# A transformer stack with a mixture of experts: GpSimd's masked keys, its low weight parts, ScalarE's high parts and VectorE's router steps put in another order

### What does this kernel compute?

```
# L1_xattn: 16 heads of 16, keys and values are the context
scores = einsum("bhqd,bhkd->bhqk", q, k) * SCALE        # then the causal mask, softmax, times v
# L1_ffn
scores = softmax(x @ gate_weight.T)                     # 1024 tokens, 32 experts
group_scores = scores.reshape(T, 8, 4).max(-1);  keep the best 3 of 8 groups
topk_weight, topk_idx = top_k(scores of those groups, 6);  topk_weight /= topk_weight.sum() + 1e-20
for each expert:  y += weight * ((silu(x @ w1.T) * (x @ w3.T)) @ w2.T)
shared = silu(x @ sw1.T) * (x @ sw3.T) @ sw2.T
x = x + tanh(g) * (y + shared)
```

### Which lines change?

`rstd(2)` is cut in two: after the first half's power GpSimd makes the first unit's masked keys, then the second half's power, and the other 15 units only when all of layer 2's norm is done. In the mixture GpSimd waits for the end of the norm (`ln_ready`) and then makes the low parts of all four first weights in a row, two of which came between the shared expert's low parts; ScalarE makes the third and fourth high parts between the two halves of its `split_hi`. VectorE's tie steps (scan, sum, addition, comparison) become `router_ties` and stand behind the shared expert's third product.

```diff
@@ -623,11 +623,11 @@
                     pool.wait_ge(scaled, b + 1)
                     nc.gpsimd.tensor_tensor(X[:, b, :], X[:, b, :], tmp[:, b % 2, :], ALU.add).then_inc(x_new, 1)
 
-            def rstd(n):
+            def rstd(n, halves=(0, 1)):
 
                 if n:
                     pool.wait_ge(ln_ready, B * n)
-                for h in range(2):
+                for h in halves:
                     half = slice(h * PAIRS, (h + 1) * PAIRS)
                     pool.wait_ge(moments_ready, B * n + PAIRS * (h + 1))
                     nc.gpsimd.tensor_scalar(VE[:, half], MV[:, half, 1], LN_EPS, None, ALU.add).then_inc(vareps_ready, 1)
@@ -650,19 +650,22 @@
                 j = 4 + NT3 + i
                 nc.gpsimd.tensor_scalar(RAWD3[:, i, :], RAWD3[:, i, :], SWI[:, j:j + 1], MAGIC, ALU.mult, ALU.add).then_inc(wround_ready, 1)
 
-            def head_keys(a, keys):
+            def head_keys(a, keys, units=range(2 * B)):
 
                 pool.wait_ge(ident_ready, 9)
-                for s in range(2 * B):
+                for s in units:
                     b, k = s // 2, s % 2
                     if s >= 2:
                         pool.wait_ge(at_scores, 16 * a + s - 1)
                     src = keys[:, k, b * P:(b + 1) * P].rearrange("p (a t) -> p a t", a=1).broadcast_to([P, HT_, P])
                     nc.gpsimd.tensor_tensor(KM[:, k], src, HALFM[:].rearrange("p (h a) -> p h a", a=1).broadcast_to([P, HT_, P]), ALU.mult).then_inc(at_keys, 1)
 
-            rstd(2)
+            rstd(2, (0,))
             pool.wait_ge(x_new, 2 * B)
-            head_keys(0, CTXT)
+            head_keys(0, CTXT, range(1))
+            rstd(2, (1,))
+            pool.wait_ge(ln_ready, 3 * B)
+            head_keys(0, CTXT, range(1, 2 * B))
 
             pool.wait_ge(scales_loaded, 3 * 16)
             for row, g in ((SPR, 2), (SDR, 7), (BPR, 2)):
@@ -682,7 +685,8 @@
                 nc.gpsimd.tensor_tensor(WL[:, slot], RAWE[:, slot], WH[:, slot].bitcast(F32), ALU.subtract).then_inc(w_lo, 1)
 
             pool.wait_ge(x_new, 3 * B)
-            for j in range(2):
+            pool.wait_ge(ln_ready, 4 * B)
+            for j in range(4):
                 weights_lo(j)
 
             def shared_lo(t):
@@ -692,12 +696,8 @@
                     pool.wait_ge(down_done, t - 1)
                 nc.gpsimd.tensor_tensor(HLE[:, t % 2], HE[:, t % 2], HHE[:, t % 2].bitcast(F32), ALU.subtract).then_inc(lo_done, 1)
 
-            weights_lo(2)
-            shared_lo(0)
-            shared_lo(1)
-            weights_lo(3)
-            shared_lo(2)
-            shared_lo(3)
+            for t in range(4):
+                shared_lo(t)
 
             def pool_quad(i, last):
 
@@ -965,7 +965,10 @@
             act.wait_ge(x_new, 3 * B)
             for j in range(2):
                 weights_hi(j, 16, None)
-            split_hi(3)
+            split_hi(3, FIRST_HALF)
+            for j in range(2, 4):
+                weights_hi(j, 16, None)
+            split_hi(3, SECOND_HALF)
             for g in range(2):
                 act.wait_ge(lgT_psum, g + 1)
                 nc.scalar.activation(COMBT[:, g * NB:(g + 1) * NB], ps[0:E, 4 + g, :], ACT.Copy).then_inc(lgT_ready, 1)
@@ -975,8 +978,6 @@
                 expert_silu(t, t % 2)
                 if t:
                     expert_hi(t - 1, (t - 1) % 2, up_done, t)
-                if t % 2 == 0:
-                    weights_hi(2 + t // 2, 16, None)
             expert_hi(3, 1, up_done, 4)
             act.wait_ge(combT_psum, 1)
             nc.scalar.activation(COMBT[:], ps[0:E, 2:4, :].rearrange("p b n -> p (b n)"), ACT.Copy).then_inc(combT_ready, 1)
@@ -1421,6 +1422,8 @@
                 sixth = TOP8[:, :, TOPK - 1:TOPK].broadcast_to([P, B, E])
                 link(nc.vector.tensor_tensor(GT[:], SC[:], sixth, ALU.is_gt))
                 link(nc.vector.tensor_tensor(EQ[:], SC[:], sixth, ALU.is_equal))
+
+            def router_ties():
                 link(nc.vector.tensor_tensor_scan(PRE[:].rearrange("p b e -> p (b e)"), RUN[:], EQ[:].rearrange("p b e -> p (b e)"),
                                                   0.0, ALU.mult, ALU.add))
                 link(nc.vector.tensor_reduce(RM[:], GT[:], AX.X, ALU.add))
@@ -1458,6 +1461,7 @@
             expert_up(1, 1)
             router_experts()
             expert_up(2, 0)
+            router_ties()
             router_weights()
             expert_up(3, 1)
```

### What did one profiled run look like?

How to read it: one execution, slowest core, us unless ns; L and a number is a source line. 1 busy time by engine, 2 the same in 40 slices (tenths; PEclk the granted TensorE clock), 3 DMA queues, 4 the chain that set the end, 5 groups by cost and what they waited for, 6 DMA issues and landing times.

```text
span 707.9 us, 9896 instructions
## 1 busy us (share of the span) xinstructions
PE 603.9 (85%) x3300; PEld 438.5 (62%) x3313; DVE 511.2 (72%) x880; ACT 333.3 (47%) x524; POOL 296.4 (42%) x258
## 2 busy tenths in 40 slices
PE   5988987998588999999999999994798746599776
PEld 3556765554367888888888888873455422477453
DVE  6997768898694656666565756567789788964795
ACT  3754354777343343343333343331576528443683
POOL 4001323223233656666656666543133346510163
PEclk9998999999799999999999999997899979899996
DMA  8810004400205333334333243003000000000001
GB/s 285 302 62 30 1 1 147 179 1 1 91 0 179 126 126 105 126 126 145 124 116 126 104 146 132 33 1 89 1 1 1 1 2 0 1 1 0 1 15 46
DMA packets 26791, 52.62 MB, mean 74 GB/s; under 512 B 3218, under 2 KB 15588, under 8 KB 26372
## 3 DMA queue, kind: packets, MB, share of 16 engines
q1 hardware_dynamic: 26756, 52.17, 21.3%
HBM read 49.40 MB, written 2.76 MB: 74 GB/s over the span
## 4 chain that ended last, share of the span: by engine, by line
PE 59%; DVE 16%; ACT 7%; issue 4%; POOL 3%; ACTq 0%; DVEq 0%; POOLq 0%
PE ps L1951 25%; PE ps L1960 12%; PE ps L1855 3%; PE ps L1819 2%; PE ps L1876 2%; DVE EX L1333 2%; DVE MX L1330 2%; DVE LN L1168 2%; PE ps L1806 2%; ACT EX L932 1%; PE ps L1717 1%; PE ps L2067 1%; DVE T L1657 1%; PE ps L2057 1%; PE ps L2086 1%
## 5 line engine op out<-in xcount | busy, mean ns | idle before, releaser
L710 POOL TENSOR_TENSOR HE<-HE,CE 128x512 f32<-128x512 f32 x64 | 103.5, 1617 | 102.8 <-DVE HE L1444 96.3
L956 ACT ACTIVATE SGE<-ps 128x512 f32<-128x512 f32 x68 | 40.7, 598 | 154.7 <-PE ps L1951 154.7
L1444 DVE TENSOR_TENSOR HE<-SGE,ps 128x512 f32<-128x512 f32 x68 | 46.4, 682 | 84.7 <-ACT SGE L956 84.6
L1951 PE MATMUL ps<-LH,WH 128*128 128x512 f32 x272 | 84.5, 392 | 2.7 <-DVE HE L1444 2.7
L1951 PE MATMUL ps<-LL,WH 128*128 128x512 f32 x272 | 84.5, 392 | 0.0
L1951 PE MATMUL ps<-LH,WL 128*128 128x512 f32 x272 | 84.2, 391 | 0.0
L1450 DVE TENSOR_TENSOR HLE<-HE,HHE 128x512 fp32r<-128x512 f32 x64 | 50.9, 795 | 16.7 <-ACT HHE L963 16.7
L1951 PEld LDWEIGHTS ps<-LH,WH 128*128 128x128 f32 x272 | 51.1, 189 | 14.0 <-issue 3.4
L1951 PEld LDWEIGHTS ps<-LH,WL 128*128 128x128 f32 x272 | 51.5, 189 | 10.8
L1951 PEld LDWEIGHTS ps<-LL,WH 128*128 128x128 f32 x272 | 51.5, 189 | 10.7
L713 POOL TENSOR_TENSOR WL<-RAWE,WH 128x768 fp32r<-128x768 f32 x30 | 56.8, 1895 | 0.0
(11 more groups left out here) (317 smaller groups left out, 1299.0 us busy)
## 6 DMA issues: line engine op xcount, KB each, us to landing
CE<-comb SPq DMA_DIRECT2D x32, 512.0 KB, 3.9
RAWE<-in_moe SPq DMA_DIRECT2D x34, 384.0 KB, 4.3
W2F<-in_w SPq DMA_DIRECT2D x1, 3072.0 KB, 12.3
W2S<-in_w SPq DMA_DIRECT2D x8, 384.0 KB, 4.5
RAWGU<-in_wgu SPq DMA_DIRECT2D x1, 1408.0 KB, 6.4
X<-in_x SPq DMA_DIRECT2D x2, 512.0 KB, 4.0
CTXT<-in_ctxT SPq DMA_DIRECT2D x1, 1024.0 KB, 5.1
CTX<-in_ctx SPq DMA_DIRECT2D x1, 1024.0 KB, 8.3
```

The costliest lines, as they stand in the source:

```text
L710: nc.gpsimd.tensor_tensor(HE[:, g], HE[:, g], CE[:, slot, g * NB:(g + 1) * NB], ALU.mult).then_inc(ce_done, 1)
L956: nc.scalar.activation(SGE[:, q], ps[:, 2 * q, :], ACT.Silu).then_inc(silu_done, 1)
L1444: nc.vector.tensor_tensor(HE[:, q], SGE[:, q], ps[:, 2 * q + 1, :], ALU.mult).then_inc(up_done, 1)
L1951: last = nc.tensor.matmul(ps[:, 2 * q + m, :], w[:, slot, (2 * m + k) * P:(2 * m + k + 1) * P], x[:, k, g * NB:(g + 1) * NB], start=n == 0 ...
```

### What were the times without the change?

| what | us |
|---|---|
| median of 3 executions | 713.9 (711.7 to 714.4) |
| profiled execution, its own time | 709.78 |
| its span | 707.9 |
| stretch from 178.0 to 194.5 (norm and router's logits): PE busy, granted clock | 9.89 of 16.5, 0.69 |
| stretch from 194.5 to 211.3 (router): DVE busy, PE busy, clock | 15.43, 14.21 of 16.8, 1.00 |
| stretch from 211.3 to 227.0 (until the routed experts run): DVE busy, PE busy, clock | 6.43, 13.89 of 15.7, 0.89 |
| stretch from 227.0 to 600.0 (routed experts): PE busy, clock | 335.41 of 373, 0.97 |
| L1402, a comparison of 128x64 on DVE | 0.23 |
| L1416, a product of 128x256 on DVE | 0.42 |
| L1424, L1426, L1427, L1428 (the tie steps) on DVE | 0.69, 0.42, 0.42, 0.29 |
| L1979, PE's transposes of the router's weights: start, length | 215.79, 1.04 |
| first down product that uses a routed weight (L1960): start | 227.08 |

### Faster or slower?

Faster: a run takes 0.69% less time than it did.

The changed kernel takes 707.37 us (median of 9 executions, 703.20 to 707.63), the kernel before 710.46 us in the same comparison (9 executions, 708.84 to 714.54): a ratio of 0.9931 with a 95% interval of 0.9907 to 0.9955. That is 4.9 us off 710.46, within 3.2 to 6.6. The span of the profiled execution fell from 707.9 to 703.9 us.

The account below looks back on a forecast made before the run. No engine was taken as full: the path runs through VectorE, held up by GpSimd's large products from the same memory. Gains of 1.7 + 3.0 + 2.0 = 6.7 us take 713.9 to 707.2 us, between 703.5 and 711.0.

Parts of the forecast that it names:

- The norm ahead of the router: Second half of the norm before the router: should fall from 4.34 to about 1.4 us, a gain of 3.0 us.
- The attention's norm: Masked attention: norm's second half loses about 2.2 us, a key product ahead of the power costs about 0.5; 1.7 remain.
- The router: Two router comparisons give back 1.1 and 1.5 us, about 0.6 lost to the shared expert's low parts: 2.0 us.
- the list of two long rows: Router comparisons expected to gain: 64-wide, 1.35 us against 0.23 for its neighbour; 256-wide, 1.95 against 0.42.
- The ties: Moving them removes TensorE's 2.66 us wait in the router, but the router's weights still need them: counted as nothing.
- Everything behind is bound by TensorE and moves up whole: All work after the changed places starts earlier by the full gain, 6.7 us.
- The strongest way to slower: Short waits drop TensorE to its lower clock for the whole shared expert: 10.2 us, ending at 717.4; slower 0.04.

### Why was the prediction nearly right, and where it was off?

**The cause.** GpSimd's products of two tiles in SBUF, the on-chip memory, held up VectorE, and VectorE was on the path. With the move of the low weight parts alone (behind the norm, out of the router) the kernel took 707.95 us against 710.5, by the ratio 4.2 us less (2.1 to 6.3), where the whole change brings 4.9 (3.2 to 6.6); with the whole change but without GpSimd's wait for the end of the norm it took 710.8 us, and four normalisations took 7.32 us instead of 1.39. In the changed kernel they take 1.39 us where they took 4.34. What is held up is plain in the rows: a normalisation (tensor_scalar) waits for one GpSimd product each, a product or comparison of two SBUF tiles waits likewise (1.40 instead of 0.42 us), and one that reads PSUM, where TensorE's results lie, and one SBUF tile does not (0.69 us with GpSimd at work or without). The Trainium skill, SBUF — State Buffer, section Who interferes with whom, says as much: a tensor_scalar can enter a two-port mode and then contends with GpSimd for a shared port pair, a tensor_tensor with both inputs in SBUF contends with GpSimd's reads, the pair is an exclusive lock, so that the later one waits, and an instruction of VectorE with at most one SBUF input, outside the two-port modes, goes free. The traces agree in who waits, with the numbers just given; the ports themselves no trace shows.

**The norm ahead of the router** was forecast to bring 3.0 us. It brought 2.74 (14.96 to 12.22 us up to the first gate and up product): right.

**The attention's norm** was forecast to bring 1.7 us, 2.2 less 0.5 for GpSimd's first masked key product in the way of its power. The power was not held up (the second half's norm starts at 114.98 us, before at 114.95), but the stage gained only 1.24 us, and 1.26 with this part alone. The term was mis-sized for another reason: the norm ended 2.13 us earlier, but TensorE was then still at the attention's first scores and came to the second half's transposes at 116.82 us, so that ScalarE's copy of them ended only 1.24 us earlier. The load of ScalarE's table and the first exponential follow right behind that copy, before as after.

**The router** was forecast to bring 2.0 us, 2.6 from two comparisons less 0.6 for the shared expert's own low parts. It brought 2.99 (21.36 to 18.37 us). The sum was mis-sized, and so were its parts: the 64-wide comparison with the third best group gave 1.13 us as forecast, but the 256-wide one with the sixth best expert (EQ) only 0.55 of 1.5, as another low part stands beside it. Two more steps that I had not counted gave 0.85 and 0.65 (a sum of group flags at 1.08 us before and 0.23 after, and the other 256-wide comparison, GT, at 1.07 and 0.42), and a third, a product of scores and flags, 1.05 (1.47 and 0.42). Against that two others lost 1.35, and not 0.6, to the shared expert's low parts (0.42 to 0.80 and 0.43 to 1.40 us). The five gains less this make 2.88 of the 2.99. On a held-up chain it matters which step meets which product; the list of two long rows was not the whole list.

**The ties**, VectorE's steps that were moved behind the shared expert's third product, were counted as nothing, for the router's weights still need them. That held: with these steps alone moved the kernel even took 714.02 us, 0.33% more (0 to 0.65%). Beside the low parts they are worth nothing that shows: from the first gate and up product to the transposes it is 18.41 us without the move and 18.37 with it.

**"Everything behind is bound by TensorE and moves up whole"** is the step that did not hold. The three stretches above gained 6.96 us, a little more than the 6.7 of the forecast, but the profiled execution gained only 4.0: 0.94 went right behind them and another 2.1 behind the routed experts.

The first loss is in the stretch from the transposes of the router's weights to the first down product with a routed weight, 12.23 us instead of 11.29. Before, TensorE was at its upper level there (granted clock 1.00) and at the end waited 0.50 us for the first routed operand: the way through memory set the end, and not TensorE. In the changed kernel the granted clock is 0.86; two matmuls take 1.05 us, as at 1.2 GHz, instead of 0.62, and a down product and a gate and up product take 1.62 us more than before, so that TensorE sets the end (it comes to the routed operand at 221.07 us; the operand was ready at 220.59). The lower level alone does not explain the length, though. With only GpSimd's masked keys moved the same stretch, whose program is then as before, took 12.31 us, and with the whole change but without GpSimd's wait for the norm 12.25, at granted clocks of 0.99 and 1.00. There the weights came back from memory later (GpSimd's first product with them starts 9.1 to 9.2 us after the transposes, against 8.1 before and 8.3 in the changed kernel; SyncE's four transfers of them took 3.5 and 3.6 us to issue, against 2.6 before and 1.8 in the changed kernel), and TensorE waited 1.4 to 1.5 us for the routed operand. So the 0.94 us are seen in the profiles, but whether the change costs them or the profile of the kernel before was a short one is open.

The second loss is where the programs are the same. That stretch took 225.0 to 225.6 us in the profiles of three of the six kernels and 227.1 to 227.3 in the other three, at clocks of 0.90 and of 0.87 to 0.89. The longer kind came with the low weight parts moved alone, the ties moved alone and the whole change, the shorter with the kernel before, the masked keys moved alone and the whole change without GpSimd's wait for the norm; whether the change has a part in that or chance has is open.

**The strongest way to slower** was TensorE at its lower level for the whole shared expert, priced at 10.2 us. The lower level came, but 1.62 us of it. The price was also a little high: the slow product's 4.58 us run to the end of its last matmul, and the 2.72 beside it to the start of the next product. Like with like it is 4.42 us (211.37 to 215.79), which makes the price 9.6.

**The time.** 707.2 us was forecast and 707.37 measured, but from another start: 713.9 was the median of three executions, and 710.46 that of nine. The step was 4.9 us (3.2 to 6.6), or 3.1 between the medians, and not 6.7. The range and the direction held; that the two times meet so closely is luck: the start was 3.4 us too high, and the step between the medians 3.6 us smaller than forecast.

### What carries over to other kernels?

Look for rows of VectorE that are longer than their like, and see whether GpSimd is at work in the same microseconds. If so, a wait on GpSimd that moves its products beside instructions that read PSUM, or beside the other engines, can be worth more than it costs (here 1.55 us of GpSimd for 7.24 us on the path). Having an operand ready earlier can make a hold-up worse, since it lets GpSimd run more products in a row: four instead of two here, and a norm of 7.32 us instead of 4.34. Removing a wait of TensorE is worth nothing while the next wait behind it has the same end; count the path to the event that everything needs, and then compare profiles stretch by stretch between the same events, since a single span carries a few microseconds that no edit made, and so can a single stretch (11.29 and 12.31 us with the same program in it).

### What did the runs show of the hardware that was not expected?

- The length of TensorE's waits did not by itself decide at which level it ran behind them. In the changed kernel it waited 1.56 us ahead of the transposes and 1.29 behind them, and the next two products took 1.62 us more than at the upper level. Without GpSimd's wait for the end of the norm it waited 1.55 and 1.28 us in the same places, and no product behind was slow (granted clock 1.00).
